# Second attention's key and value sums inside the second graph stream, its output inside the third, and a turned inner layer of the first experts

**Trace summary.** How to read it: one execution, slowest core, us unless ns; L and a number is a source line. 1 busy time by engine, 2 the same in 40 slices (tenths; PEclk the granted TensorE clock), 3 DMA queues, 4 the chain that set the end, 5 groups by cost and what they waited for, 6 DMA issues and landing times.

```text
span 5749.6 us, 74760 instructions
## 1 busy us (share of the span) xinstructions
PE 4073.4 (71%) x17795; PEld 2838.0 (49%) x17795; DVE 3468.9 (60%) x10658; ACT 2754.3 (48%) x5942; POOL 3352.1 (58%) x3492
## 2 busy tenths in 40 slices
PE   4996766666663697777777776655655656797998
PEld 3564544454443584455555555434444444333665
DVE  5377766666677537778788787745555555622111
ACT  2365666666642233578888887522222222243222
POOL 0124777777755645377777777377777777112222
PEclk9998778877875798889899898877778787898999
DMA  4293555555541333244444444344444444200110
GB/s 129 79 285 87 142 139 139 139 139 140 140 117 58 116 119 120 84 130 133 133 133 133 132 132 134 97 130 129 129 129 129 129 129 129 75 30 27 37 32 27
DMA packets 347521, 660.26 MB, mean 115 GB/s; under 512 B 78867, under 2 KB 196641, under 8 KB 346697
## 3 DMA queue, kind: packets, MB, share of 16 engines
q0 software_dynamic: 156336, 433.90, 27.8%
q1 hardware_dynamic: 180992, 213.07, 12.7%
q10 hardware_dynamic: 9772, 8.50, 0.5%
HBM read 541.11 MB, written 115.45 MB: 114 GB/s over the span
## 4 chain that ended last, share of the span: by engine, by line
PE 24%; issue 14%; DVE 12%; POOL 11%; DMA 5%; ACT 3%; DVEq 1%; POOLq 0%; SPq 0%; ACTq 0%
POOL AR L1004 7%; PE ps L1228 6%; DMA AR<-D_z,SRCI 4%; PE ps L2604 4%; PE ps L2585 3%; PE ps L2293 3%; POOL AR L1682 2%; PE ps L2081 2%; DVE AR L1118 1%; PE ps L2305 1%; POOL D_sx L1672 1%; PE ps L1190 1%; DVE AR L1091 1%; DVE AR L1096 1%; PE ps L2070 1%
## 5 line engine op out<-in xcount | busy, mean ns | idle before, releaser
L1004 POOL DMA_INDIRECT AR<-D_z,SRCI x1856 | 1801.3, 971 | 675.3 <-issue 496.7
L1228 PE MATMUL ps<-AR 128*128 128x264 f32 (+2 forms) x5568 | 1764.4, 471 | 212.8 <-DVE AR L1091 74.1
L1228 PEld LDWEIGHTS ps<-AR 128*128 128x128 f32 x5568 | 1240.8, 234 | 524.1 <-issue 149.9
L1004 POOL DMA_INDIRECT AR<-D_h,SRCI x904 | 872.9, 966 | 277.3 <-issue 241.6
L1118 DVE TENSOR_TENSOR AR<-ps,AR 128x264 f32 (+2 forms) x1392 | 588.2, 423 | 163.6 <-DVE AR L1118 128.2
L1275 ACT ACTIVATE AR<-iota_n,NREL 128x128 f32<-128x128 f32 x1856 | 587.3, 389 | 14.2 <-PE ps L1228 10.6
L1096 DVE TENSOR_TENSOR AR<-AR,ps 128x1024 f32<-128x1024 f32 x464 | 558.3, 1203 | 0.3 <-ACT AR L1304 0.3
L1198 PE MATMUL ps<-ident,AR 128*128 128x128 f32 (+2 forms) x174 | 61.1, 351 | 658.6 <-DVE AR L1039 658.6
L1037 DVE TENSOR_TENSOR AR<-AR 128x128 f32<-128x128 f32 (+2 forms) x174 | 49.1, 282 | 786.4 <-SPq L981 784.6
L1292 ACT ACTIVATE AR<-ps 128x128 f32<-128x128 f32 (+2 forms) x174 | 46.5, 267 | 839.1 <-PE ps L1198 834.1
L1288 ACT ACTIVATE AR<-AR,ones 128x1024 bf16<-128x1024 bf16 x348 | 399.5, 1148 | 11.3
(11 more groups left out here) (443 smaller groups left out, 7747.0 us busy)
## 6 DMA issues: line engine op xcount, KB each, us to landing
AR<-D_rel SPq DMA_DIRECT2D x348, 256.0 KB, 3.5
D_sx<-AR SPq DMA_DIRECT2D x8, 6370.0 KB
AR<-D_z,SRCI POOLq DMA_INDIRECT x1856
AR<-D_h,SRCI POOLq DMA_INDIRECT x928
D_y<-AR SPq DMA_DIRECT2D x106, 128.0 KB, 1.7
AR<-in_L_ffn_Wd SPq DMA_DIRECT2D x8, 1024.0 KB, 12.1
AR<-D_mask SPq DMA_DIRECT2D x58, 128.0 KB
D_h<-AR SPq DMA_DIRECT2D x49, 132.0 KB, 1.7
```

The costliest lines, as they stand in the source:

```text
L1004: e.indirect_dma_start(out=GV[:, u % 48, :], out_offset=None, in_=D_row[L.i], in_offset=bass.IndirectOffsetOnAxis(ap=SRCI[:, u:u + 1], axi ...
L1228: t = e.matmul(banks[n % 3][:, 0:YW], Sr[:, u % 8, :], GV[:, u % 48, L.GW - YW:L.GW], start=(i == 0), stop=(i == 1))
```

**Old kernel.**

| what | value |
|---|---|
| median of three runs | 5757.75 us |
| profiled execution: its own time / its span | 5751.42 / 5749.6 us |
| TensorE, matmuls | 4073.4 us, 71% of the span |
| VectorE | 3468.9 us, 60% |
| ScalarE | 2754.3 us, 48% |
| GpSimd | 3352.1 us, 58% |
| mean granted TensorE clock | 0.849 |

**Reference program.**

```python
# first experts, for every token: two of eight experts
for e in range(E):
    h = jax.nn.gelu(tokens @ w1[e] + b1[e], approximate=False)
    y = h @ w2[e] + b2[e]
    out = out + combine[:, e:e + 1] * y
# second attention, beside the graph attention on the same normalised rows
qkv = x @ W_qkv + b_qkv
q, k, v = jnp.split(qkv, 3, axis=2)
q = q - jnp.mean(q, axis=2, keepdims=True)
k = k - jnp.mean(k, axis=2, keepdims=True)
q2 = q * q
k2 = k * k
k2 = _l2_normalize(k2 / (k2s + EPS_DIV), axis=-2)   # k2s: sum of k2 over the features
q2 = _l2_normalize(q2 / (q2s + EPS_DIV), axis=-1)
kv = jnp.einsum('bnc,bnd->bcd', k2, v)
t2 = jnp.einsum('bnc,bcd->bnd', q2, kv) / math.sqrt(N)
attn = v + t2
return attn @ W_out + b_out
```

**Patch.**

- The keys, values and their sums leave mix1a and become the side work of the second stream (Sums1). It reads x again, normalises and turns each tile itself, and keeps the accumulated sum in one PSUM bank, so the second stream's weights have one bank where they had two. A wait in `back` guards that bank.
- The output of the attention (Out1) moves unchanged from the second stream to the third, with GpSimd's addition of the output bias.
- In the first experts the inner layer is computed turned: the weights are the stationary operand and the tokens the moving one, in four matmuls of 128 columns where there were two of 256. VectorE copies the expert's weights into a ring for it. The two transposes behind that layer fall away.
- The loads move with their users: the weights of the attention's output are loaded between the second and third stream, and those of the last experts after the third.

```diff
-        BK_AD, BK_T, BK_W = banks[4], banks[5], banks[6:8]
+        BK_AD, BK_T = banks[4], banks[5]
+        BK_W = (banks[6:8], [banks[6], banks[6]], banks[6:8])
...
-                w = BK_W[(L.k0 + k) % 2]
+                if L.i == 1 and k:
+                    e.wait_ge(m_ready, 4 * (L.k0 + k))
+                w = BK_W[L.i][(L.k0 + k) % 2]
...
+            for m in range(2):
+                e.dma_start(b1T[:, :].rearrange("p (e n) -> p e n", e=8)[:, :, m], A["L0_ffn_b1"][:, 128 * m:128 * m + 128].rearrange("e p -> p e")).then_inc(ffn0_in, 16)
...
+                    e.wait_ge(x_w1, s + 1)
+                    for m in range(2):
+                        for k in range(2):
+                            t = e.matmul(banks[2 + s % 2][:, 128 * m:128 * m + 128], rw1[s % 2][:, k, 128 * m:128 * m + 128], rxe[s % 3][:, k, :], start=(k == 0), stop=(k == 1))
                     t.then_inc(x_hps, 1)
...
-                if 2 <= r < NE2 + 2:
-                    s = r - 2
-                    e.wait_ge(x_hb, s + 1)
-                    if s >= 2:
-                        e.wait_ge(x_h, s - 1)
-                    for k in range(2):
-                        t = e.transpose(banks[4 + s % 2][:, 128 * k:128 * k + 128], rh0[s % 3][:, 128 * k:128 * k + 128], ident[:, :])
-                    t.then_inc(x_htr, 1)
...
-                    e.wait_ge(x_htr, s + 1)
+                    e.wait_ge(x_hb, s + 1)
                     if s >= 3:
                         e.wait_ge(x_ps, s - 2)
-                    e.activation(rhe[s % 3][:, :, :], banks[4 + s % 2][:, 0:256].rearrange("p (k t) -> p k t", k=2), ACT.Gelu).then_inc(x_h, 1)
+                    e.activation(rhe[s % 3][:, :, :], rh0[s % 3][:, :].rearrange("p (m t) -> p m t", m=2), ACT.Gelu).then_inc(x_h, 1)
...
+            def picked(s):
+
+                w = walk1.to(s, 256, KW0, 7)
+                e.tensor_copy(rw1[s % 2][:, :, :], WA1k[:, :, bass.ds(w, 256)]).then_inc(x_w1, 1)
+
+            e.wait_ge(experts_in, 64 + 128)
+            picked(0)
+            picked(1)
...
+                        e.wait_ge(x_h, r - 2)
+                    bias = b1T[:, bass.ds(w, 2)].unsqueeze(2).to_broadcast([128, 2, 128])
+                    e.tensor_tensor(rh0[r % 3][:, :].rearrange("p (m t) -> p m t", m=2), banks[2 + r % 2][:, 0:256].rearrange("p (m t) -> p m t", m=2), bias, ALU.add).then_inc(x_hb, 1)
+                    if r + 2 < NE2:
+                        picked(r + 2)
...
         mark1 = AR.at
         AR.reset(mark_side)
+        KV = AR.take(2, 256)
+        mark_kv = AR.at
+        Wkx, bkx = AR.take(2, 512), AR.take(512)
+        kx, kxT = AR.take(256), AR.take(2, 128)
+        rkv, rsq, rs1 = AR.ring(2, 512), AR.ring(2, 512), AR.ring(3, 8)
+        sq_sum, nm = AR.take(256), AR.take(8)
+        AR.reset(mark_kv)
...
-            e.dma_start(Wq[:, :, :], A["L1_mix_W_qkv"].rearrange("(k p) n -> p k n", p=128)).then_inc(mix1_in, 16)
-            e.dma_start(bq[:, :], A["L1_mix_b_qkv"].partition_broadcast(128)).then_inc(mix1_in, 16)
-            w = A["L1_mix_W_qkv"].rearrange("(k p) n -> p k n", p=128)
...
+            e.dma_start(Wkx[:, :, :], A["L1_mix_W_qkv"].rearrange("(k p) n -> p k n", p=128)[:, :, 256:768]).then_inc(mix1_in, 16)
+            e.dma_start(bkx[:, :], A["L1_mix_b_qkv"][256:768].partition_broadcast(128)).then_inc(mix1_in, 16)
...
-            def keys(b):
-                kv, sm = rkv[b % 4], rs1[b % 4]
-                e.wait_ge(k1_ps, b + 1)
-                if b >= 4:
-                    e.wait_ge(k1_acc, b - 3)
-                e.tensor_tensor(kv[:, :], banks[4 + b % 2][:, :], bq[:, 256:768], ALU.add).then_inc(k1_taken, 1)
-                e.wait_ge(k1_taken, b + 1)
-                e.tensor_reduce(sm[:, 0:1], kv[:, 0:256], AX.X, ALU.add).then_inc(*dv.up())
-                e.wait_ge(*dv.now())
-                e.tensor_scalar(sm[:, 0:1], sm[:, 0:1], -1.0 / 256, None, ALU.mult).then_inc(k1_sum, 1)
...
-                e.tensor_tensor(sq_sum[0:K, :], sq_sum[0:K, :], rsq[b % 4][0:K, 256:512], ALU.add).then_inc(k1_added, 1)
...
-            for t in range(NB + 17):
+            for t in range(NB + 10):
...
-                if 0 <= t - 14 < NB:
-                    keys(t - 14)
-                if 0 <= t - 15 < NB:
-                    inverse(t - 15)
-                if 0 <= t - 17 < NB:
-                    squares(t - 17)
...
-            for r in range(NB + 6):
-                if r >= 6:
-                    b = r - 6
-                    K = 128 if b < 48 else LAST
-                    e.wait_ge(k1_done, b + 1)
-                    for j in range(2):
-                        t = e.matmul(banks[6 + j][:, 0:256], rsq[b % 4][0:K, 128 * j:128 * j + 128], rkv[b % 4][0:K, 256:512], start=(b == 0), stop=(b == NB - 1))
-                    t.then_inc(k1_acc, 1)
+            for r in range(NB + 2):
...
-                    if b >= 2:
-                        e.wait_ge(k1_taken, b - 1)
-                    for k in range(2):
-                        t = e.matmul(banks[4 + b % 2][:, 0:512], XT1[:, k, 128 * b:128 * b + 128], Wq[:, k, 256:768], start=(k == 0), stop=(k == 1))
-                    t.then_inc(k1_ps, 1)
...
+        BK_O, BK_K = banks[3], banks[7]
+
+        class Sums1:
+
+
+            def after_scores(self, e, r):
+                b = r - 1
+                if 0 <= b < NB:
+                    kv, sm = rkv[b % 2], rs1[b % 3]
+                    e.wait_ge(k1_ps, b + 1)
+                    if b >= 2:
+                        e.wait_ge(k1_acc, b - 1)
+                    e.tensor_tensor(kv[:, :], BK_O[:, :], bkx[:, :], ALU.add).then_inc(k1_taken, 1)
+                    e.wait_ge(k1_taken, b + 1)
+                    e.tensor_reduce(sm[:, 0:1], kv[:, 0:256], AX.X, ALU.add).then_inc(*dv.up())
+                    e.wait_ge(*dv.now())
+                    e.tensor_scalar(sm[:, 0:1], sm[:, 0:1], -1.0 / 256, None, ALU.mult).then_inc(k1_sum, 1)
+
+            def before_runs(self, e, r):
+                b = r
+                if b < NB:
+                    if b:
+                        e.wait_ge(kx_tr, b)
+                    xn_of(e, kx[:, :], b).then_inc(kx_ready, 1)
+                if r == 0:
+                    e.memset(sq_sum[:, :], 0.0).then_inc(k1_added, 1)
+                if r == NB + 4:
+                    e.wait_ge(nm_sqrt, 2)
+                    e.tensor_scalar(nm[:, 2:4], nm[:, 0:2], 1e-12, None, ALU.max).then_inc(*dv.up())
+                    e.wait_ge(*dv.now())
+                    e.reciprocal(nm[:, 4:6], nm[:, 2:4]).then_inc(*dv.up())
+                    e.wait_ge(*dv.now())
+                    e.wait_ge(k1_acc, NB)
+                    for j in range(2):
+                        e.tensor_scalar(KV[:, j, :], BK_K[:, 256 * j:256 * j + 256], nm[:, 4 + j:5 + j], None, ALU.mult)
+
+            def before_reference(self, e, r):
+                b = r - 1
+                if 0 <= b < NB:
+                    sm = rs1[b % 3]
+                    e.wait_ge(k1_sq, b + 1)
+                    e.tensor_scalar(sm[:, 2:3], sm[:, 1:2], 1e-7, None, ALU.add).then_inc(*dv.up())
+                    e.wait_ge(*dv.now())
+                    e.reciprocal(sm[:, 3:4], sm[:, 2:3]).then_inc(k1_ready, 1)
+
+            def after_weigh3(self, e, r):
+                b = r - 2
+                if 0 <= b < NB:
+                    K = 128 if b < 48 else LAST
+                    e.wait_ge(k1_done, b + 1)
+                    e.wait_ge(k1_added, b + 1)
+                    e.tensor_tensor(sq_sum[0:K, :], sq_sum[0:K, :], rsq[b % 2][0:K, 256:512], ALU.add).then_inc(k1_added, 1)
+
+
+            def after_quad0(self, e, r):
+                b = r - 2
+                if 0 <= b < NB:
+                    K = 128 if b < 48 else LAST
+                    e.wait_ge(k1_done, b + 1)
+                    for j in range(2):
+                        t = e.matmul(BK_K[:, 256 * j:256 * j + 256], rsq[b % 2][0:K, 128 * j:128 * j + 128], rkv[b % 2][0:K, 256:512], start=(b == 0 and j == 0), stop=(b == NB - 1 and j == 1))
+                    t.then_inc(k1_acc, 1)
+                if r == NB + 3:
+                    e.wait_ge(k1_added, NB + 1)
+                    e.wait_ge(k1_taken, NB)
+                    for j in range(2):
+                        t = e.matmul(BK_O[:, j:j + 1], sq_sum[:, 128 * j:128 * j + 128], ones[:, 0:1], start=True, stop=True)
+                    t.then_inc(nm_ps, 1)
+
+            def after_cols(self, e, r):
+                b = r
+                if b < NB:
+                    e.wait_ge(kx_ready, b + 1)
+                    if b:
+                        e.wait_ge(k1_taken, b)
+                    for k in range(2):
+                        t = e.transpose(BK_O[:, 128 * k:128 * k + 128], kx[:, 128 * k:128 * k + 128], ident[:, :])
+                    t.then_inc(kx_tr, 1)
+
+            def after_back(self, e, r):
+                b = r
+                if b < NB:
+                    e.wait_ge(kx_T, b + 1)
+                    for k in range(2):
```

(115 more changed lines are left out.)

70 lines of the change are left out of this document (17 added, 53 removed).

**Estimate beforehand.** TensorE was taken to bind mix1a (then the gathers) and the first experts, GpSimd's pace both streams. Terms -75 - 30 + 30 + 5 + 5, about -65 us, gave 5692 us, range 5640 to 5742.

**After the run.** The kernel now needs 1.8% less time.

The changed kernel takes 5653.56 us (median of 4 runs, 5652.64 to 5655.32), the kernel before 5757.3 us: ratio 0.9823, 95% interval 0.9811 to 0.9836. That is 104 us less. The forecast was 65 us less with a range of 5640 to 5742 us: the time lies inside, the way is right, the gain is larger than forecast. The profiled execution took 5653.41 us, its span is 5651.6 us.

What follows compares the result with a forecast made beforehand.

Steps and rivals of the forecast that it cites:

- mix1a: Stage joining the experts' rows and building the second tables: gathers bind instead of TensorE, about 150 us for 225, -75 us.
- First experts: TensorE-bound stage: two transposes go, eight short records replace four long ones, an estimated +0.05 us a tile, +5 us.
- Second stream: GpSimd's output addition (750 ns, 49 times) leaves this stream, whose other engines have room: about -30 us.
- Third stream: GpSimd's output addition comes here, 49 times; the other engines have room for the side work: about +30 us.
- One weight bank: Second stream: the single bank delays a hand-over by about 1 us a round, which the other engines' room takes up.
- Later loading of the last weights: Loading the last layer's weights later costs up to 5 us.
- The way in which the kernel would have ended slower: Third stream paced by its VectorE and TensorE exchange, 23 us a round: +115 us, 5780 us; slower given 0.06.

**Why the prediction was right in direction and range, and short in size.**

The main cause of the 104 us: the key and value sums left the stage between the first experts and the second stream (mix1a). TensorE paced that stage, and it went from 226.6 us to 146.5 us: 80 us of the 98 us that the two profiled spans differ by. With the moves between the stages but without the turned inner layer, the kernel took 5676.65 us beside 5747.94 us.

- **mix1a, forecast -75 us, measured -80.1 us: right, mechanism and size.** The forecast took TensorE as the limit, since it was busy for 30.00 of 30.00 us, then the gathers at 1.20 us each, or 118 us for 98, plus 25 us for the ten tiles behind the last gather. Measured: 123.5 us from the first to the last gather (156.9 before) and 23.0 us behind it (69.7 before). So the larger part of the gain, 46.7 us, lies behind the last gather, where the kernel before ran its loop on for 17 tiles and the changed one for ten. VectorE was near its limit too while the gathers ran (27.58 of 30 us), and the change took work from it as well; no run took work from TensorE alone, so for the first 33.4 us the two are not told apart.
- **First experts, forecast +5 us, measured -23.6 us: this is the step that failed.** The forecast said that eight short records of TensorE in place of four long ones would cost more than the two transposes give back, "an estimated +0.05 us a tile". It gave no price for a short record; the one pace it had was the stage's mean, 30.00 us by 168 records, or 0.18 us. At that price two transposes give back 0.36 us a tile, and the turned product would have to cost 0.41 us more. Measured, it costs 0.02 us more: eight records of 128 columns were busy for 1.06 us a tile, four of 256 columns for 1.03 us, so half the columns had half the price. Leaving out the transposes with nothing in their place gave 26.2 us, 0.25 us a tile, and the turned layer alone 23.8 us (5723.76 us beside 5747.94 us).
- **Second stream, forecast -30 us, measured -22.7 us: the size was near, the reason half right.** The forecast gave the gain to GpSimd's addition and said that the other engines had room. The first is so: nothing longer than the usual 0.3 us stood before any gather of that stream, and without side work it took 1164.3 us, with the additions put back 1194.6 us. The second is not: VectorE's idle 114 of 600 us were not room, since 65 of them were waits for TensorE in the exchange of the output's side work. With the addition alone left out of the kernel before, the kernel took 5761.55 us beside 5748.07 us: no gain. So both limits had to go, and the change took both. The sum: -30.3 us for the additions, -1.4 us down to the stream without side work, and +9.0 us because the 928 gathers themselves are busy longer beside the new side work (891.8 us, 882.9 us without any). Why they are longer is not shown. That the forecast came near is in part luck, since it did not ask whether the rounds could follow.
- **Third stream, forecast +30 us, measured +33.3 us: right.** GpSimd's sequence paced it. Without the addition it took 1205.0 us where it takes 1232.1 us, so 27 us are the addition; 6 us are longer gathers (916.6 us busy before, 923.1 us with the output's other work and no addition). The way in which the kernel would have ended slower, rounds of 23 us by the exchange of VectorE and TensorE, did not come: a round took 21.2 us. The third stream has less work of its own (VectorE busy for 644 us and ScalarE for 301 us of 1199 us before, where the second stream without side work has 729 and 732 us of 1164 us), which fits that the same side work found room there; no run tried it.
- **One weight bank, forecast hidden: right for the stream of the kernel before.** With that alone the kernel before took 5748.86 us beside 5747.94 us.
- **Later loading of the last weights, forecast up to +5 us: no cost seen.** From the last gather to the end the profiled executions took 834.4 to 836.8 us with the early loads and 833.9 to 835.2 us with the later ones, so the -2.3 us of the table are within the spread.

The profiled spans differ by 98 us where 65 were forecast. Of the 33 us between, 29 are the experts, 5 mix1a, 7 the last experts' stage and 3 the small rest, less 7 in the second stream and 3 in the third.

**What to carry to other kernels.**

Before giving a stream's pace to one cause, look at both sides of the hand-over. If the gathering engine waits for free buffers, the rounds are the limit; if VectorE waits for landed rows, the gathers are. In the second stream before neither waited for the other, and that is the sign of two limits at one length, where only an edit that lifts both shows a gain. An operation on the engine that paces a stage costs most of its length each time: a bias of 0.74 us on GpSimd, 49 times, was worth replacing by a small matmul on TensorE (1232 to 1205 us). Do not price a TensorE record by the stage's mean: half the columns cost half here, and turning a product to save two transposes paid nearly the transposes' whole price. The transposes themselves were worth less (0.12 us) than their busy time over count (0.19 us), so a run that leaves them out is the better measure.

**What the runs showed of the hardware that was not expected.**

- Gathers of 128 rows follow each other every 1.25 us on GpSimd, 0.945 us of it busy and 0.30 us before it, when nothing holds them up: 928 of them took 1164.3 us in the second stream without side work. In the third stream before a gather is longer in the mean, 916.6 us busy for 928 (0.988 us) beside 882.9 us for 928 (0.951 us), with single ones up to 1.7 us. That is why the third stream took 1198.8 us with no side work and no addition, 34 us more than the second at its shortest. The Trainium skill's "GPSIMD Engine Reference" (section 8, Key points) says that GpSimd shares its SBUF interfaces with VectorE, and that VectorE instructions in a 2-port mode or with two SBUF inputs contend with it. The third stream is where VectorE builds the matrices with 928 operations of 0.35 us; that this is the reason, and which kind these operations are, no run here shows.
- An addition of 0.74 us put between gathers costs 0.55 to 0.62 us of the stream, a little less than its length.
- A reload of ScalarE's tables took 1283 ns (99 in the second stream), and with 98 of them gone ScalarE was busy for 122.7 us less, 1.25 us each. The Trainium skill's "ScalarE: Activation LUTs" (section "What ACT_TABLE_LOAD costs") gives the same ~1283 ns for the load and ~2.66 us for the whole switch with its drain. The trace here shows only the first: the load at 2909.16 us starts 0.02 us after the operation before it has ended, and the next operation starts 0.01 us behind it. Leaving the reloads out gained nothing in that stream.
- With less other work a coupled stream can get slower: without GpSimd's addition the second stream of the kernel before took 1209.6 us in place of 1196.0, at a mean granted TensorE clock of 0.87 in place of 0.88 (0.5 is the level of 1.2 GHz, 1 that of 2.4 GHz). Whether the clock is the cause stays open; the kernel without table reloads showed 0.87 and 1204.1 us in its profiled execution, and 1195.9 us at 0.87 came up too, with the turned inner layer alone.
